# Two-layer transformer block: unit order of the causal attention, and how far ahead the row maxima are taken in the full attention

## The chip, the cores and the metric

One core of a Trainium2 chip runs the kernel, in one launch. The metric is the device time of that launch in microseconds (us); the median of the runs is what is compared. TensorE (PE in the profile) has two clock levels here, 1.2 and 2.4 GHz, and the profile tells which was granted.

## The reference

The input x is 2048 rows of 128. Four blocks follow one another, each added to x and each fed by a layer norm of x: a causal attention, a gated feed-forward network, a full (unmasked) attention, and a mixture of 8 experts of which each row takes 2. What matters here are the two attentions: 16 heads of 8 columns, 2048 queries against 2048 keys.

```python
scores = jnp.einsum('bhsd,bhtd->bhst', q, k) / scale
scores = jnp.where(causal[None, None], scores, -jnp.inf)   # first attention only
attn = jax.nn.softmax(scores.astype(jnp.float32), axis=-1).astype(x.dtype)
out = jnp.einsum('bhst,bhtd->bhsd', attn, v)
```

The softmax subtracts each row's maximum, so the scores are needed twice: once for the maxima of the rows, once, transposed, for the exponentials.

## The kernel before

`attention_phase(nc, k, layer)` is called twice: layer 0 is the causal attention, layer 1 the full one. The 2048 queries are cut into C = 4 chunks of 512, the heads into G = 4 groups of HG = 4. A **unit** is one chunk c with one group g; there are NU = 16. `units` (L310) lists them in order: chunk 0 with its four groups, then chunk 1, 2 and 3. A unit has a step for each block of 128 keys it needs: 16 in the full attention, 4(c + 1) in the causal one. The chunk's own four blocks (its last four steps) are the diagonal: there each next step has 128 columns fewer.

A step of a unit does this. TensorE makes the transposed scores of 4 heads (`scores`, L442) in a ring of three banks; ScalarE takes the exponential of each into `probs` (L539); in a diagonal step POOL zeroes the masked triangle (L508); TensorE multiplies the step before with the values (`values`, L455) into the accumulator bank. When a unit is over, VectorE copies the accumulator to `outT` (`take_acc`, L590), which the values of the next unit wait for.

The maxima must be known before a unit starts, since they enter as extra rows of its query tile `Q`. A **maxima pair**, as `reductions(n)` lists them (two heads of one 128-query tile against up to 512 keys), is a pair of TensorE matmuls (`score_maxima`, L423; on the diagonal also mask matmuls, L430) into one of two buffers of two banks, and one VectorE reduction (`reduce`, L559) that frees it. A causal unit of chunk 0, 1, 2, 3 has 6, 14, 22, 30 pairs, of which 6 are on the diagonal and come last; a full unit has 32, all of 512 keys. After the last pair of a unit VectorE runs three small instructions (`maximum` L565 or L568, `shift_high` L582, `shift_low` L586), TensorE turns the result (`turn_shift`, L408) and ScalarE copies it into `Q` in two instructions (`take_shift`, L524). In a unit's first step the queries of the unit two ahead are built (L398, L400) and copied (L517).

The pairs are done beside other units' steps. `ahead` (L323) says how many of a unit's pairs are done two units ahead: in a causal unit 6 of 8 parts, in a full one 3 of 8 parts. `plan(n)` lays the pairs that unit n carries, the last ones of unit n + 1 and then the first ones of unit n + 2, over the half-steps ("slots") of unit n, in proportion to the slots' columns: each slot issues two scores matmuls, then its maxima, then values. `shift_after` puts the turn for unit n + 1 in the second half of the last but one step, ahead of that slot's maxima, and by the end of that step's first slot all of unit n + 1's pairs have been issued. `segment` gives VectorE the same order. Ahead of unit 0 stands a stretch with no steps, the **lead-in**: all pairs of unit 0, then the first ones of unit 1, then the turn of unit 0:

```python
            for item in first_reductions(0) + last_reductions(0) + first_reductions(1):
                score_maxima(*item)
            turn_shift(0)
            for n in range(NU):
                unit(n)
```

By these rules the causal units 0 to 15 carry 6, 6, 12, 14, 14, 14, 20, 22, 22, 22, 28, 30, 30, 30, 8 and 0 pairs, and the causal lead-in has 10, all on the diagonal. Full units 0 to 13 carry 32 each, unit 14 carries 20, unit 15 none, and the full lead-in has 12 + 20 + 12 = 44.

Of the kernel before, what the change touches and what calls it, by code (L numbers as in the profile page):

```python
# [22 lines left out]
C = S // CW  # L23
TC = CW // P
HG = 4
G = H // HG
# [279 lines left out]
def attention_phase(nc, k, layer):  # L306

    causal = layer == 0
    scale = SCALE0 if causal else SCALE1
    units = [(c, g) for c in range(C) for g in range(G)]  # L310
    NU = len(units)
    steps = [TC * (c + 1) if causal else T for c, g in units]

    def reductions(n):
        c = units[n][0]
        out = [(t, (b,), a, CW, False) for a in range(c if causal else C) for t in range(TC) for b in (0, 1)]
        if causal:
            for t in range(TC):
                out += [(t, heads, c, (t + 1) * P, True) for heads in (((0, 1),) if t < 2 else ((0,), (1,)))]
        return out  # L320

    first_col = lambda n, kt: max(0, kt - TC * units[n][0]) * P if causal else 0
    ahead = [len(reductions(n)) * (6 if causal else 3) // 8 for n in range(NU)]  # L323
    first_reductions = lambda n: [(n, i) for i in range(ahead[n])] if n < NU else []
    last_reductions = lambda n: [(n, i) for i in range(ahead[n], len(reductions(n)))] if n < NU else []
    m_base = [sum(len(reductions(m)) for m in range(n)) for n in range(NU + 1)]
# [44 lines left out]
    with ExitStack() as ctx:  # L371
        sem = lambda s: ctx.enter_context(nc.semaphore(f"{name}_{s}"))
        e_ready, e_done, pv_done, acc_free = sem("e_ready"), sem("e_done"), sem("pv_done"), sem("acc_free")
# [5 lines left out]
        acc = k.bank[7]  # L379
# [167 lines left out]
        def _(dve):  # L547
# [39 lines left out]

            def take_acc(n):
                dve.wait_ge(pv_done, s_base[n + 1])
                dve.tensor_copy(k.outT(n), acc).then_inc(acc_free, 1)  # L590

            def segment(n):
                acc_after = sum(len(slot) for slot in plan(n + 1)[:2]) if 0 <= n < NU - 1 else 0
                follow = [lambda: maximum(n + 2), lambda: shift_high(n + 2), lambda: shift_low(n + 2)] if n + 2 < NU else []
                urgent = len(last_reductions(n + 2))
                todo = last_reductions(n + 2) + first_reductions(n + 3)
                for i in range(len(todo) + 1):
                    if n >= 0 and i == acc_after:
                        take_acc(n)
                    if i >= urgent and follow:  # L600
                        follow.pop(0)()
                    if i < len(todo):
                        reduce(*todo[i])
                for step in follow:
                    step()
# [351 lines left out]
def build(nc, i, out):  # L957

    k = Core()
    with ExitStack() as ctx:  # L960
# [101 lines left out]
        norm_phase(nc, k, "norm0", first=True)  # L1062
        project_phase(nc, k, 0)
        attention_phase(nc, k, 0)
        output_phase(nc, k, 0)
        norm_phase(nc, k, "norm1", have_stats=True)
        ffn_phase(nc, k)
        norm_phase(nc, k, "norm2", loads=k.latent_loads)
        project_phase(nc, k, 1)
        attention_phase(nc, k, 1)  # L1070
        output_phase(nc, k, 1)
        norm_phase(nc, k, "norm3", have_stats=True)
# [78 lines left out]
```

## Time and profile before

| | us |
|---|---|
| median of 3 runs (lowest, highest) | 1884.07 (1877.11, 1885.36) |
| the profiled execution's own time | 1888.39 |
| its span | 1886.5 |
| PE busy | 1735.7 (92%) |
| DVE (VectorE) busy | 1159.0 (61%) |
| ACT (ScalarE) busy | 1157.5 (61%) |
| POOL busy | 81.4 (4%) |

Times in rows are us from the start of the span. "x" is a number of instructions. PE is the matmul side of TensorE, PEld its weight loads; L559 is line 559 of the kernel. PEclk is the granted TensorE clock as a share of 2.4 GHz, so 0.50 is 1.2 GHz throughout. In a table of busy times each row is one stretch: its bounds, its length, and per engine the busy us with the instructions that ran in it. In a timeline a row is a start, a duration, an engine, a line and an instruction, with the idle time ahead of it and who ended it in brackets. In the causal units the VectorE count is the pairs carried plus three or four small instructions.

### The profile page before, as it was taken

The numbers are of one execution on the slowest core, as the hardware profiler recorded it, in microseconds if no ns is written. First come the engines' busy times: TensorE is split into PE (matmuls) and PEld (weight loads), VectorE is DVE, ScalarE is ACT, GpSimd is POOL, SyncE is SP. The second block draws the span as 40 slices with busy tenths as digits, with TensorE's granted clock in tenths as the row PEclk, the third lists the DMA queues.
The fourth block names the chain that finished last, engine by engine and source line by source line (L and its number), as shares of the span: only waits on it lengthen the run. The fifth ranks groups of instructions, "written<-read, shape, count | busy, mean of one in ns | idle before, by whom it ended". The sixth has DMA issues, their size and how long they took to land. (4 is left out here: it accounts for less than half of the span.)

```text
span 1886.5 us, 31101 instructions
## 1 busy us (share of the span) xinstructions
PE 1735.7 (92%) x12744; PEld 799.2 (42%) x12744; DVE 1159.0 (61%) x1566; ACT 1157.5 (61%) x2092; POOL 81.4 (4%) x158
## 2 busy tenths in 40 slices
PE   6889999999998999676999999999999999599999
PEld 3444433433335444332333333333333334467776
DVE  7566677788614110359898899999999852411111
ACT  3446667668784222240788888888888887133433
POOL 3110101000000000020000000000000000000000
PEclk9567788889898999775899999999999999689999
DMA  3100000000000000100000000000000000010000
GB/s 100 62 1 1 1 1 1 1 1 1 1 1 1 1 0 0 53 1 0 1 1 2 1 1 1 2 1 1 2 1 1 2 1 1 1 35 19 14 22 22
DMA packets 16763, 17.07 MB, mean 9 GB/s; under 512 B 2994, under 2 KB 13695, under 8 KB 16127
## 3 DMA queue, kind: packets, MB, share of 16 engines
q1 hardware_dynamic: 16639, 15.32, 2.6%
q8 instruction: 90, 1.47, 0.3%
q14 instruction: 34, 0.28, 0.0%
HBM read 14.26 MB, written 1.05 MB: 8 GB/s over the span
## 5 line engine op out<-in xcount | busy, mean ns | idle before, releaser
L559 DVE TENSOR_REDUCE maxp<-banks 128x2 f32<-128x1024 f32 (+3 forms) x800 | 943.5, 1200 | 214.1 <-PE banks L430 107.9
L539 ACT ACTIVATE probs<-banks 128x512 f32<-128x512 f32 (+3 forms) x1664 | 855.6, 571 | 242.7 <-PE banks L442 220.9
L455 PE MATMUL banks<-probs,V 128*9 128x256 f32 (+3 forms) x6272 | 508.9, 398 | 7.0 <-POOL probs L508 6.1
L442 PE MATMUL banks<-Q,K 64*128 64x512 f32 (+3 forms) x1664 | 466.3, 507 | 27.8 <-ACT Q L524 20.6
L423 PE MATMUL banks<-K,Q 64*128 64x512 f32 (+3 forms) x1664 | 394.3, 453 | 28.8 <-DVE maxp L559 27.9
L442 PEld LDWEIGHTS banks<-Q,K 64*128 64x128 f32 x1664 | 191.5, 194 | 411.1 <-ACT probs L539 305.4
L423 PEld LDWEIGHTS banks<-K,Q 64*128 64x128 f32 x1664 | 188.1, 210 | 81.8 <-DVE maxp L559 64.8
L455 PEld LDWEIGHTS banks<-probs,V 128*9 128x9 f32 x6272 | 93.6, 89 | 257.9 <-ACT probs L539 188.7
L951 DVE SCALAR_TENSOR_TENSOR x<-banks,wts,x 128x128 f32<-128x128 f32 x128 | 36.0, 344 | 198.1 <-PE banks L914 198.1
L939 ACT ACTIVATE work<-banks,eb 128x512 f32<-128x512 f32 x128 | 86.3, 687 | 105.2 <-PE banks L905 102.8
L914 PEld LDWEIGHTS banks<-work 128*128 128x128 f32 x1024 | 118.1, 192 | 11.5 <-issue 11.5
L905 PE MATMUL banks<-xnT,work 128*128 128x512 f32 x256 | 116.8, 605 | 6.5 <-DMA eb<-in_eb 6.5
L914 PE MATMUL banks<-work 128*128 128x128 f32 x1024 | 118.2, 275 | 0.0
L739 PE MATMUL banks<-work,flex 128*128 128x512 f32 x256 | 110.5, 592 | 0.0
L524 ACT ACTIVATE Q<-banks 32x1024 fp32r<-32x1024 f32 x64 | 65.0, 1016 | 64.5 <-PE banks L408 63.5
L777 DVE TENSOR_TENSOR work<-banks,s_rows 128x128 f32<-128x128 f32 x16 | 3.5, 282 | 122.4 <-PE banks L746 122.4
L590 DVE COPY outT<-banks 128x512 f32<-128x512 f32 x32 | 21.8, 683 | 90.2 <-PE banks L455 90.2
L739 PEld LDWEIGHTS banks<-work,flex 128*128 128x128 f32 x256 | 48.7, 190 | 61.2 <-issue 61.2
L508 POOL TENSOR_SCALAR_AFFINE_SELECT probs<-probs 128x256 f32<-128x256 f32 x128 | 52.0, 406 | 490.3 <-ACT probs L539 489.3
L762 ACT ACTIVATE work<-banks,sh 128x512 f32<-128x512 f32 x32 | 22.0, 687 | 82.7 <-PE banks L739 82.7
L905 PEld LDWEIGHTS banks<-xnT,work 128*128 128x128 f32 x256 | 47.9, 195 | 58.3 <-issue 54.9
L132 PE MATMUL banks<-ident,xn 128*128 128x128 f32 x64 | 17.2, 462 | 26.9 <-DVE xn L114 26.9
(126 smaller groups left out, 861.3 us busy)
## 6 DMA issues: line engine op xcount, KB each, us to landing
tables<-in_tables SPq DMA_DIRECT2D x2, 2048.0 KB, 9.7
work<-in_ew SPq DMA_DIRECT2D x16, 256.0 KB, 3.0
flex<-in_h SPq DMA_DIRECT2D x2, 1024.0 KB, 8.1
x<-in_x SPq DMA_DIRECT2D x4, 256.0 KB, 4.3
out<-x SPq DMA_DIRECT2D x4, 256.0 KB, 2.3
cst<-in_consts SPq DMA_DIRECT2D x1, 865.0 KB, 6.1
flex<-in_w SPq DMA_DIRECT2D x3, 256.0 KB, 3.0
flex<-in_w_qk SPq DMA_DIRECT2D x1, 256.0 KB, 5.9
```

The costliest lines, as they stand in the source:

```text
L423: mm = pe.matmul(out, k.Q[rows, n % 3, b, t * P:(t + 1) * P], k.K[rows, 2 * g + b, a * CW:a * CW + w], start=True, stop=True)
L442: mm = pe.matmul(ebank(e)[:, first:CW], k.K[rows, 2 * g + b, kt * P:(kt + 1) * P], k.Q[rows, n % 3, b, first:CW], start=True, stop=True)
L455: mm = pe.matmul(acc[32 * j:32 * j + HD + 1, low:high], k.V9[:, kt, g * HG + j, :], k.probs[:, slot + j, low:high], start=(kt == 0), stop= ...
L508: pool.affine_select(out=tile, in_=tile, compare_op=ALU.is_ge, fill=0.0, base=0, pattern=[[0, 2], [1, P]], channel_multiplier=-1).then_inc ...
L524: copy = act.activation(k.Q[rows, n % 3, :, :], ebank(e)[rows, :].unsqueeze(1).to_broadcast([HALF - SHIFT_ROW, 2, CW]), ACT.Copy)
L539: act.activation(k.probs[:, HG * (s % 2) + j, first:CW], ebank(e)[:, first:CW], ACT.Exp, scale=scale).then_inc(e_done, 1)
L559: dve.tensor_reduce(dst, src, AX.X, ALU.max).then_inc(m_done, 1)
L739: mm = pe.matmul(hb[m % 2][:, :], w[:, b, m * P:(m + 1) * P], src[:, b, :], start=(b == 0), stop=(b == HB - 1))
L905: pe.matmul(ub[m][:, :], k.ew1[:, q, m * P:(m + 1) * P], k.xnT[:, c * CW:(c + 1) * CW], start=True, stop=True).then_inc(up_ready, 1)
L914: mm = pe.matmul(yb[c % 2][:, t * P:(t + 1) * P], k.hid[:, c % 2, b, t * P:(t + 1) * P], k.ew2[:, q, b, :], start=(b == 0), stop=(b == HB ...
L939: act.activation(k.hid[:, c % 2, m, :], ub[m][:, :], ACT.Gelu, bias=k.eb1[:, q, m:m + 1]).then_inc(act_ready, 1)
L951: dve.scalar_tensor_tensor(k.x[:, i, :], yb[c % 2][:, t * P:(t + 1) * P], k.wts[:, i, bass.ds(e, 1)], k.x[:, i, :], ALU.mult, ALU.add).the ...
```

## The change

Two tables of numbers change. The causal units come in two rounds: for each group chunk 1 and then chunk 2, and after these eight units for each group chunk 3 and then chunk 0. The share taken two units ahead becomes 12 of 16 parts in the causal attention (as before) and 3 of 16 in the full one, so 6 of 32 pairs in place of 12. The copy to `outT` is put where the output phase looks for the unit. The number of instructions on every engine stays the same.

```diff
--- before.py
+++ after.py
@@ -307,7 +307,8 @@
 
     causal = layer == 0
     scale = SCALE0 if causal else SCALE1
-    units = [(c, g) for c in range(C) for g in range(G)]
+    orders = ((1, 2), (3, 0)) if causal else ((c,) for c in range(C))
+    units = [(c, g) for order in orders for g in range(G) for c in order]
     NU = len(units)
     steps = [TC * (c + 1) if causal else T for c, g in units]
 
@@ -320,7 +321,7 @@
         return out
 
     first_col = lambda n, kt: max(0, kt - TC * units[n][0]) * P if causal else 0
-    ahead = [len(reductions(n)) * (6 if causal else 3) // 8 for n in range(NU)]
+    ahead = [len(reductions(n)) * (12 if causal else 3) // 16 for n in range(NU)]
     first_reductions = lambda n: [(n, i) for i in range(ahead[n])] if n < NU else []
     last_reductions = lambda n: [(n, i) for i in range(ahead[n], len(reductions(n)))] if n < NU else []
     m_base = [sum(len(reductions(m)) for m in range(n)) for n in range(NU + 1)]
@@ -587,7 +588,7 @@
 
             def take_acc(n):
                 dve.wait_ge(pv_done, s_base[n + 1])
-                dve.tensor_copy(k.outT(n), acc).then_inc(acc_free, 1)
+                dve.tensor_copy(k.outT(units[n][0] * G + units[n][1]), acc).then_inc(acc_free, 1)
 
             def segment(n):
                 acc_after = sum(len(slot) for slot in plan(n + 1)[:2]) if 0 <= n < NU - 1 else 0
```

By the unchanged rules of `plan` the units then carry, in their new order (chunk in brackets): 16 (1), 20 (2), 16 (1), 20 (2), 16 (1), 20 (2), 28 (1), 12 (2), 24 (3), 12 (0), 24 (3), 12 (0), 24 (3), 12 (0), 2 (3), 0 (0). The causal lead-in has 14 + 16 = 30 pairs, the full one 6 + 26 + 6 = 38, and unit 14 of the full attention carries 26. Lines below 311 have numbers one higher after the change.

VectorE at the start of the causal attention, before: `128x2x2` is a reduction over both heads at once (diagonal), `128x2` one head pair.

```order
L548 MEMSET banks 128x512
L559 TENSOR_REDUCE maxp<-banks 128x2x2 x2
L559 TENSOR_REDUCE maxp<-banks 128x2 x4
L565 TENSOR_SCALAR negm<-maxp 128x16
L559 TENSOR_REDUCE maxp<-banks 128x2x2
L582 CAST shiftM<-negm 128x4x2x2
L559 TENSOR_REDUCE maxp<-banks 128x2x2
L586 TENSOR_TENSOR shiftM<-negm,shiftM 128x4x2x2
L559 TENSOR_REDUCE maxp<-banks 128x2 x4
```

The same place now:

```order
L549 MEMSET banks 128x512
L560 TENSOR_REDUCE maxp<-banks 128x2 x8
L560 TENSOR_REDUCE maxp<-banks 128x2x2 x2
L560 TENSOR_REDUCE maxp<-banks 128x2 x4
L569 TENSOR_REDUCE negm<-maxp 128x16
L560 TENSOR_REDUCE maxp<-banks 128x2
L583 CAST shiftM<-negm 128x4x2x2
L560 TENSOR_REDUCE maxp<-banks 128x2
L587 TENSOR_TENSOR shiftM<-negm,shiftM 128x4x2x2
L560 TENSOR_REDUCE maxp<-banks 128x2 x14
L560 TENSOR_REDUCE maxp<-banks 128x2x2 x2
```

Ahead of the lead-in's end there are now 24 reductions over 512 keys beside the diagonal ones of unit 0, and the small diagonal ones of the second unit are gone from it.

VectorE in the full attention, from one unit's three small instructions to the next unit's, before:

```order
L568 TENSOR_REDUCE negm<-maxp 128x16
L559 TENSOR_REDUCE maxp<-banks 128x2
L582 CAST shiftM<-negm 128x4x2x2
L559 TENSOR_REDUCE maxp<-banks 128x2
L586 TENSOR_TENSOR shiftM<-negm,shiftM 128x4x2x2
L559 TENSOR_REDUCE maxp<-banks 128x2 x12
L590 COPY outT<-banks 128x512
L559 TENSOR_REDUCE maxp<-banks 128x2 x18
L568 TENSOR_REDUCE negm<-maxp 128x16
```

and now:

```order
L569 TENSOR_REDUCE negm<-maxp 128x16
L560 TENSOR_REDUCE maxp<-banks 128x2
L583 CAST shiftM<-negm 128x4x2x2
L560 TENSOR_REDUCE maxp<-banks 128x2
L587 TENSOR_TENSOR shiftM<-negm,shiftM 128x4x2x2
L560 TENSOR_REDUCE maxp<-banks 128x2 x6
L591 COPY outT<-banks 128x512
L560 TENSOR_REDUCE maxp<-banks 128x2 x24
L569 TENSOR_REDUCE negm<-maxp 128x16
```

The three small instructions stand six reductions later in a unit: in its slots 26 to 28 in place of 20 to 22.

TensorE in full unit 14, in the last but one step (L442 scores, L423 maxima, L455 values, L408 the turn), before:

```order
L442 MATMUL banks<-Q,K 128x512 x2
L423 MATMUL banks<-K,Q 128x512 x2
L455 MATMUL banks<-probs,V_55 9x256 x4
L442 MATMUL banks<-Q,K 128x512 x2
L423 MATMUL banks<-K,Q 128x512 x4
L455 MATMUL banks<-probs,V_55 9x256 x4
L442 MATMUL banks<-Q,K 128x512 x2
L408 MATMUL banks<-identr,shiftM 128x128 x4
```

and now:

```order
L443 MATMUL banks<-Q,K 128x512 x2
L424 MATMUL banks<-K,Q 128x512 x2
L456 MATMUL banks<-probs,V_55 9x256 x4
L443 MATMUL banks<-Q,K 128x512 x2
L424 MATMUL banks<-K,Q 128x512 x6
L456 MATMUL banks<-probs,V_55 9x256 x4
L443 MATMUL banks<-Q,K 128x512 x2
L409 MATMUL banks<-identr,shiftM 128x128 x4
```

The slot ahead of the turn has three pairs in place of two.

## Rows read from the trace of the kernel before

**Rows 1.** Busy time by stage: the two stretches before the units, and the causal units.

```profile
core 0: us, PE busy (x) PEld busy (x) DVE busy (x) ACT busy (x) POOL busy (x), PEclk, DMA share, GB/s
...
55.80:70.15 14.35, 10.14 (x85) 6.68 (x86) 10.05 (x13) 3.31 (x3) 0.00 (x0) 0.50 0.42 144
70.15:581.10 510.95, 481.33 (x4118) 203.16 (x4113) 329.02 (x338) 351.10 (x698) 51.61 (x127) 0.82 0.00 1
...
849.80:903.20 53.40, 36.03 (x95) 13.90 (x93) 50.28 (x47) 3.34 (x4) 0.00 (x0) 0.50 0.00 0
```

**Rows 2.** Timeline, VectorE, start of the causal attention (start us, us, instruction).

```profile
55.81 0.69 DVE L559 TENSOR_REDUCE maxp<-banks 128x4 f32<-128x512 f32 x1 [3.45 <-PE banks L430]
56.83 5.47 DVE L559 TENSOR_REDUCE maxp<-banks 128x4 f32<-128x1024 f32 x5 [0.32 <-PE banks L430]
...
62.42 0.68 DVE L559 TENSOR_REDUCE maxp<-banks 128x4 f32<-128x512 f32 x1
```

**Rows 3.** Timeline, VectorE, start of the full attention.

```profile
849.84 36.28 DVE L559 TENSOR_REDUCE maxp<-banks 128x2 f32<-128x1024 f32 x32 [3.23 <-PE banks L423]
```

**Rows 4.** Busy time by unit, causal attention, units 1 to 12, 14 and 15.

```profile
85.70:100.10 14.40, 13.67 (x122) 7.06 (x121) 7.15 (x10) 9.40 (x20) 3.25 (x8) 0.70 0.01 2
100.10:121.00 20.90, 18.59 (x128) 8.55 (x126) 14.44 (x16) 9.07 (x21) 3.25 (x8) 0.60 0.00 1
121.00:144.90 23.90, 21.71 (x138) 10.39 (x138) 16.27 (x18) 9.34 (x21) 3.25 (x8) 0.50 0.00 1
144.90:171.50 26.60, 25.19 (x218) 11.04 (x218) 16.82 (x18) 18.14 (x37) 3.25 (x8) 0.76 0.00 1
171.50:198.30 26.80, 25.39 (x218) 10.89 (x216) 16.83 (x18) 18.06 (x36) 3.25 (x8) 0.75 0.01 2
198.30:228.30 30.00, 27.75 (x216) 11.94 (x214) 23.40 (x24) 18.03 (x37) 3.25 (x8) 0.78 0.00 1
228.30:261.20 32.90, 30.05 (x238) 13.12 (x235) 25.44 (x26) 18.07 (x37) 3.25 (x8) 0.75 0.00 0
261.20:297.50 36.30, 34.99 (x316) 14.64 (x314) 26.32 (x26) 26.67 (x53) 3.25 (x8) 0.83 0.01 2
297.50:334.30 36.80, 35.48 (x318) 14.95 (x314) 26.55 (x26) 26.65 (x52) 3.25 (x8) 0.82 0.01 2
334.30:373.60 39.30, 36.48 (x328) 15.78 (x325) 32.15 (x32) 26.82 (x53) 3.25 (x8) 0.88 0.00 1
373.60:413.30 39.70, 36.59 (x330) 15.19 (x328) 34.50 (x34) 26.32 (x52) 3.25 (x8) 0.91 0.01 1
413.30:457.60 44.30, 42.93 (x412) 17.33 (x409) 35.92 (x34) 35.28 (x69) 3.25 (x8) 0.92 0.00 1
...
502.40:543.40 41.00, 38.79 (x361) 14.73 (x359) 10.06 (x12) 33.48 (x67) 3.25 (x8) 0.90 0.01 1
543.40:581.10 37.70, 35.56 (x302) 12.49 (x301) 0.69 (x1) 31.17 (x64) 2.85 (x7) 0.91 0.00 1
```

**Rows 5.** Busy time of steps: unit 5, unit 12, and a full-attention unit's first two.

```profile
171.50:181.80 10.30, 10.30 (x56) 4.53 (x54) 6.32 (x8) 5.54 (x11) 0.00 (x0) 0.50 0.01 2
427.60:444.80 17.20, 17.20 (x170) 6.02 (x168) 17.16 (x17) 15.20 (x28) 0.00 (x0) 1.00 0.00 1
1122.10:1129.00 6.90, 6.62 (x46) 2.41 (x44) 5.29 (x6) 5.20 (x11) 0.00 (x0) 1.00 0.00 0
```

**Rows 6.** Busy time by unit, full attention, units 5 and 14.

```profile
1122.10:1165.20 43.10, 42.32 (x386) 15.19 (x384) 39.48 (x37) 37.54 (x69) 0.00 (x0) 1.00 0.01 1
1510.10:1553.00 42.90, 40.79 (x356) 14.72 (x354) 25.73 (x25) 36.14 (x66) 0.00 (x0) 0.96 0.00 1
```

**Rows 7.** Timeline, TensorE, end of unit 14 of the full attention.

```profile
1547.81 0.63 PE L408 MATMUL banks<-identr,shiftM 128*128 128x128 f32 x4 [1.69 <-DVE shiftM L586]
```

**Rows 8.** Timeline, VectorE, end of unit 4 of the full attention.

```profile
1113.02 3.68 DVE L559 TENSOR_REDUCE maxp<-banks 128x2 f32<-128x1024 f32 x3
```

**Rows 9.** Timeline, TensorE, the same stretch.

```profile
1116.43 0.66 PE L408 MATMUL banks<-identr,shiftM 128*128 128x128 f32 x4
```

## The prediction

> **What bounds the kernel now.** I read the busy times by stage first, then those of each causal unit, then the timelines at the starts and ends of units. Three stretches matter. The causal units take 511 us; TensorE is busy in 481 of them, but at a mean clock of 0.82, and ScalarE in 351 and VectorE in 329, so no engine is full throughout [rows 1]. The two lead-ins are VectorE's alone: in the full one it works 50.28 of 53.4 us while the clock stands at 0.50, that is at 1.2 GHz, and ScalarE has 3.3 us of work [rows 1]. One reduction over 2 x 512 keys costs 36.28 / 32 = 1.134 us there, back to back, TensorE at 1.2 GHz notwithstanding [rows 3]. The reader is to see that a pair done in a lead-in is paid in full, and a pair done in a unit only in part.
>
> How large that part is stands in the table by unit [rows 4]. Chunk 1 with 14 pairs takes 26.6 and 26.8 us, with 20 pairs 30.0, with 22 pairs 32.9. Chunk 2 takes 36.3 and 36.8 with 22, 39.3 with 28, 39.7 with 30. Chunk 3 takes 44.3 with 30 and 41.0 with 8. So a pair costs 0.55 to 1.5 us in chunk 1, 0.42 in chunk 2 and 0.16 in chunk 3. The reason is in the steps: at the higher clock, two pairs a step fill VectorE just as they fill TensorE (seven steps in 17.2 us, VectorE busy 17.16 [rows 5]), so a second pair is nearly free and a third costs a whole reduction. Each unit also has its start at 1.2 GHz: the first two steps of unit 5 take 10.3 us, at 0.50 [rows 5], and the mean clock of a unit grows with its length, from 0.5 to 0.7 in chunk 0 to about 0.9 in chunk 3 [rows 4].
>
> **The causal lead-in** has 30 pairs in place of 10: 24 pairs over 512 keys come in, four diagonal ones of the old second unit go. Coming in: 24 x 1.134 = 27.2 us. Going: the first six diagonal pairs ran from 55.81 to 62.30 [rows 2], 1.08 us each, so four are 4.3 us. Net +22.9 us. TensorE does not matter, since it ran the same kind of pairs at 1.2 GHz in the full lead-in and kept VectorE supplied. Nothing else runs then, so all of it lies on the path. Bounds: +21.6 if every one of the net 20 pairs costs 1.08, +25.1 if a reduction costs the 1.23 us it takes inside a unit (3.68 us for three [rows 8]: 24 x 1.23 - 4.3). I stay at 1.134, since it comes from the other lead-in.
>
> **The causal units** lose those 20 pairs (258 in place of 278), but the pairs are dealt out otherwise. Each new unit is priced by its old kin, from rows 4:
> - chunk 1 with 16 pairs, three times: 26.7 + 2 x 0.55 = 27.8; two steps have a third pair, one of them early, so 28.0. Together 84.0.
> - the last chunk-1 unit, with 28: 32.9 with 22, and its slots hold two or three pairs, so VectorE decides: six more at about 1.0, 39 (36.2 at 0.55 each; 41.6 at the 1.45 a pair seen between 20 and 22).
> - chunk 2 with 20, three times: between 35.7 (two pairs fewer at 0.42) and 36.5 (none saved); 36.2 each, 108.6.
> - chunk 2 with 12: 32.4 by 0.42 a pair; but old unit 14, with 8 pairs, still stood 7.5 us above ScalarE's work (41.0 against 33.48), which would give 26.7 + 7.5 = 34.2. I take 34.2, the closer kin in pairs.
> - chunk 3 with 24, three times: 44.3 - 6 x 0.16 = 43.3; each now follows a chunk-0 unit, whose clock is poor, so 44.0. Together 132.0. The last, with 2 pairs: 41.0 - 6 x 0.16 = 40.0.
> - chunk 0 with 12, three times: old unit 2, also with 12, took 20.9; 21.0 each, 63.0. The last, with none, and with no queries or turn to copy: 14.4 with 6 pairs less 3.2 us of copies and the pairs' waits, 10.5 (8.5 to 12).
>
> The sum is 84.0 + 39 + 108.6 + 34.2 + 132.0 + 40.0 + 63.0 + 10.5 = 511.3 us against 510.95 before: +0.3. The 20 pairs that left are eaten by the uneven deal: a unit of 28 pairs with only eight steps, and chunk-3 units that could hide 30 pairs for 0.16 us each and get 24. With each item at its own bound the sum could be some 12 us off either way.
>
> **The full attention.** The lead-in has 38 pairs in place of 44: 6 x 1.134 = 6.8 us saved, fully, since VectorE is the only one working there [rows 1, 3]. Units 0 to 13 still carry one pair a slot, so their 43.1 us [rows 6] should stay. What moves in them is VectorE's three small instructions, from slots 20 to 22 to slots 26 to 28, closer to the turn in slot 29. Is there room? The three reductions from 1113.02 on serve slots 26 to 28, so the second ends at about 1115.5 [rows 8]. The small ones cost about 0.4 us together (50.28 us busy in the full lead-in less 44 x 1.134 [rows 1]), so the shift is ready at 1115.9 and the turn runs at 1116.43 [rows 9]: 0.5 us of room, and I cost it at nothing. Behind a late turn stand that slot's maxima and values, and ScalarE's copy into Q, so it would be felt. Unit 14 carries 26 pairs in place of 20, three of them in the slot before the turn where there were two. TensorE already waits 1.69 us there for VectorE [rows 7]; one more reduction makes it 1.1 us longer. The other five pairs have half-empty slots: unit 14 took 42.9 us with that wait, 41.2 without, against 43.1 for a full unit of which 1.4 is ScalarE's copying of queries (37.54 - 36.14 [rows 6]); 12 pairs cost 0.5, so six cost 0.3. In all -6.8 + 1.1 + 0.3 = -5.4 us. The copy to outT under its new index costs the same.
>
> **Sum:** +22.9 + 0.3 - 5.4 = +17.8 us. On the profiled execution's 1888.39 that is 1906.2; this execution is 4.3 above the median of the three runs, so the median becomes 1884.1 + 17.8 = 1902 us. No change that is smaller than 0.5%, 9.4 us, can be told from none here.
>
> **The rivals.**
> - *The clock holds across the units' ends, and it gets faster.* The first two steps of a unit took 10.3 us at 1.2 GHz [rows 5]; two such steps at 2.4 GHz, in the full attention, took 6.9. So each of the 15 changes of unit costs about 3.4 us by the clock. If the new neighbours (short beside long) keep TensorE denser, 17.8 / 3.4, or six of them, bring it level, and nine bring it under -0.5%. With ten: -34, 1868 us. For it: units 11 and 12, the densest in pairs, have the best clocks, 0.91 and 0.92. Against it: the last slots of every unit, where it thins out, are dealt as before, and 12 or 24 pairs are no denser than 22 or 30.
> - *The same, inside 0.5%.* Pairs leave causal units where they cost 0.55 to 1.5 each, and my additions for the deal are too dear: the units take 499 in place of 511. Then 1884.1 + 22.9 - 12 - 5.4 = 1890 us.
> - *Slower still, by the chunk-0 units.* A chunk-0 unit with 12 pairs stays at 1.2 GHz throughout, as old unit 3 did with 14 (23.9 us, 0.50 [rows 4]): +2.9 each, three times; and the chunk-3 unit behind starts with that clock, +2 each, four times. 1902 + 17 = 1919 us.
> - *The turn in the full attention is late.* The 0.5 us of room is not there; the wait is at most one reduction, 1.13 us, in 14 units: +16, 1918 us.
>
> In the skill's words there is another way to see the first rival. The Trainium skill (TensorE: Matmul & The Clock Gate, "Why this matters for your kernels") tells to keep TensorE free of long idle gaps between bursts of matmuls, so that it holds its full clock. By that rule alone the causal units would run at 2.4 GHz, since in unit 12 TensorE is idle for 44.3 - 42.9 = 1.4 us in all [rows 4], and the sum would be the 1868 us of the first rival or less. The trace does not follow the rule read so: that unit's clock was 0.92.
>
> **How the numbers follow.** The forecast's own case, within about 12 us of 1902, gets 0.52; the clock holding 0.12; the cheap deal 0.18; the chunk-0 units 0.13; the late turn 0.05. The range of 1882 to 1921 takes in the cheap deal with its spread below and both slower rivals above, and leaves out the clock rival. Slower by over 0.5%: 0.49 of the forecast's case, and the two slower rivals, 0.67. Within 0.5%: 0.18 and the rest of the forecast's case, 0.21. Faster: 0.12. The change does do what it says: the order of instructions shows it.
>
> **What would show it.** The causal lead-in, from the first reduction to the first exponential, should grow from 14.3 us to 37; the full one shrink from 53.4 to about 46.6; the causal units, first exponential to last, stay near 511, with a unit of chunk 1 at 39 us and chunk-0 units at 21; a full unit stay at 43.1; the wait ahead of the turn in full unit 14 be 2.8 us. The forecast is wrong if the causal units' mean clock rises well above 0.82, or if they take under 500 us.

## The result, and the profile after

| | before | changed |
|---|---|---|
| median of 12 runs each (lowest, highest), us | 1877.4 (1853.7, 1886.1) | 1888.7 (1881.4, 1904.0) |
| ratio, 95% interval | | 1.0099 [1.006, 1.0137] |
| a second comparison, 35 and 12 runs: medians, us | 1880.0 | 1888.5 |
| ratio, 95% interval | | 1.0076 [1.0042, 1.011] |
| profiled execution's own time, span, us | 1888.4, 1886.5 | 1888.9, 1887.0 |

A ratio is the time of the kernel named over the time of the kernel before, so over 1 is slower. The changed kernel is 0.8 to 1.0% slower, some 14 to 19 us by the ratios and 11.3 and 8.5 us by the medians; the forecast was +17.8 us. The ratios leave out, as slow, the runs over 1.5% above the fastest of their kernel, which here takes runs from the kernel before alone; with these counted, and without one run of 2802.9 us, the means differ by 13.0 and 11.9 us. The forecast had started from the median of three runs, 1884.1, which twelve runs put at 1877.4, so that 1888.7 stands 13 us under the 1902 forecast, inside the range. The kernel before scatters more than the changed one: its lowest run is 24 us under its median, the changed kernel's 7. The first profiled execution of the kernel before (1888.4) was slower than all twelve of its timed runs, which is why two profiles taken one of each differ by 0.5 us only. The traces are read here for how the time is made up, stage by stage, and the timed runs for the sum.

By stage, the changed kernel (bounds in us, length, busy us with instruction counts for PE, PEld, DVE, ACT and POOL, then the clock as a share of 2.4 GHz); the rows answer to [rows 1]:

```profile
core 0: us, PE busy (x) PEld busy (x) DVE busy (x) ACT busy (x) POOL busy (x), PEclk, DMA share, GB/s
...
55.80:93.60 37.80, 25.97 (x112) 11.87 (x112) 33.65 (x33) 3.56 (x4) 0.00 (x0) 0.50 0.15 54
93.60:590.70 497.10, 464.29 (x4100) 199.78 (x4098) 307.12 (x318) 350.19 (x699) 51.61 (x127) 0.85 0.00 1
...
858.50:905.10 46.60, 31.24 (x83) 12.16 (x81) 43.50 (x41) 3.34 (x4) 0.00 (x0) 0.50 0.00 0
```

The causal lead-in went from 14.3 us (first reduction to first exponential) to 37.4, the full one from 53.4 to 46.6, both at 1.2 GHz as before. The causal units went from 510.95 to 497.1 us, and their mean clock from 0.82 to 0.85. The lead-in's VectorE timeline answers to [rows 2, 3]:

```profile
56.20 9.80 DVE L560 TENSOR_REDUCE maxp<-banks 128x2 f32<-128x1024 f32 x9 [3.89 <-PE banks L424]
66.66 5.47 DVE L560 TENSOR_REDUCE maxp<-banks 128x4 f32<-128x1024 f32 x5 [0.66 <-PE banks L431]
...
74.70 15.91 DVE L560 TENSOR_REDUCE maxp<-banks 128x2 f32<-128x1024 f32 x14
```

Fourteen reductions over 512 keys follow one another in 15.91 us, 1.136 each: the price taken from the full lead-in.

The causal units of the changed kernel, twelve of the sixteen: units 0, 1, 3, 5, 6, 7, 8, 9, 10, 12, 14 and 15, of chunks 1, 2, 2, 2, 1, 2, 3, 0, 3, 3, 3 and 0. They answer to [rows 4]:

```profile
93.60:120.10 26.50, 25.40 (x232) 12.45 (x232) 17.75 (x19) 18.06 (x37) 3.25 (x8) 0.80 0.01 2
120.10:155.70 35.60, 33.86 (x294) 13.40 (x294) 24.64 (x24) 26.62 (x52) 3.25 (x8) 0.85 0.00 1
...
184.00:215.50 31.50, 29.61 (x296) 11.79 (x292) 24.40 (x24) 26.30 (x52) 3.25 (x8) 1.00 0.01 1
...
242.40:276.50 34.10, 32.34 (x296) 12.65 (x294) 24.65 (x24) 26.54 (x52) 3.25 (x8) 0.90 0.00 1
276.50:313.10 36.60, 30.00 (x245) 12.55 (x241) 32.04 (x32) 17.92 (x37) 3.25 (x8) 0.86 0.00 1
313.10:348.10 35.00, 32.71 (x322) 14.63 (x319) 13.60 (x16) 25.91 (x53) 3.25 (x8) 0.88 0.01 2
348.10:392.90 44.80, 43.11 (x370) 17.26 (x370) 30.00 (x28) 35.28 (x69) 3.25 (x8) 0.88 0.00 1
392.90:414.00 21.10, 18.75 (x164) 10.06 (x162) 13.02 (x16) 9.38 (x20) 3.25 (x8) 0.64 0.00 1
414.00:455.10 41.10, 39.01 (x372) 15.24 (x370) 29.78 (x28) 34.95 (x69) 3.25 (x8) 1.00 0.00 1
...
477.70:522.70 45.00, 43.31 (x370) 17.43 (x370) 30.02 (x28) 35.29 (x68) 3.25 (x8) 0.88 0.01 1
...
543.80:581.10 37.30, 34.96 (x321) 13.26 (x319) 3.69 (x6) 33.19 (x67) 3.25 (x8) 1.00 0.01 2
581.10:590.70 9.60, 8.54 (x62) 2.73 (x61) 0.69 (x1) 5.97 (x16) 2.85 (x7) 0.64 0.00 0
```

What to see is the clock column. Three units stand at 1.00, the second chunk-2 unit (31.5 us), the second chunk-3 unit (41.1) and the last chunk-3 unit (37.3); no unit of the kernel before does. Where a chunk-2 unit has lost its clock at the start (0.85) it takes 35.6 for the same 20 pairs; and unit 12, with the same work as unit 10, takes 45.0 at 0.88 for 41.1. Holding the clock is worth some 4 us to a unit here.

The end of the full attention, units 14 and 15, and TensorE's two waits in unit 14; they answer to [rows 6, 7]:

```profile
1511.00:1556.00 45.00, 42.24 (x372) 14.96 (x374) 32.87 (x31) 36.30 (x66) 0.00 (x0) 0.95 0.00 1
1556.00:1592.70 36.70, 35.87 (x310) 12.36 (x310) 0.69 (x1) 33.65 (x64) 0.00 (x0) 0.97 0.01 1
```

```profile
1547.04 0.50 PE L424 MATMUL banks<-K,Q 64*128 64x512 f32 x2 [0.72 <-DVE maxp L560]
...
1550.12 0.64 PE L409 MATMUL banks<-identr,shiftM 128*128 128x128 f32 x4 [1.60 <-DVE shiftM L587]
```

Unit 14 went from 42.9 to 45.0 us. With three pairs in the slot ahead of the turn TensorE waits twice for VectorE: 0.72 us for a free buffer, then 1.60 for the shift, 2.3 together for 1.7 before. Unit 14 up to its turn and the first 5 us of unit 15, in the kernel before and then in the changed one:

```profile
1510.10:1547.80 37.70, 35.60 (x322) 12.84 (x321) 25.73 (x25) 31.94 (x60) 0.00 (x0) 1.00 0.00 1
1553.00:1558.00 5.00, 4.84 (x41) 1.59 (x40) 0.69 (x1) 4.35 (x9) 0.00 (x0) 1.00 0.02 3
```

```profile
1511.00:1550.10 39.10, 36.42 (x334) 12.95 (x333) 32.87 (x31) 32.19 (x60) 0.00 (x0) 1.00 0.00 1
1556.00:1561.00 5.00, 4.64 (x30) 1.15 (x30) 0.69 (x1) 4.09 (x8) 0.00 (x0) 0.77 0.01 3
```

Up to the turn the unit grew by 1.4 us. Another 0.7 came behind the turn and 0.9 in unit 15, which began at a lower clock than before.

In units 0 to 13 of the full attention nothing changed: 43.1 us each. The last small instruction and the turn, in VectorE's and TensorE's timelines; they answer to [rows 8, 9]:

```profile
1116.62 0.18 DVE L587 TENSOR_TENSOR shiftM<-negm,shiftM 128x16 fp32r<-128x16 f32 x1
```

```profile
1117.47 0.66 PE L409 MATMUL banks<-identr,shiftM 128*128 128x128 f32 x4
```

The shift is ready at 1116.8, the turn runs at 1117.47: 0.67 us of room, where the forecast had 0.5.

### The profile page after: what moved, and what is told of

Same layout as the page of the kernel before. It is cut to its first block and busy times, and to the rows that moved or that the text cites. A ratio compares the mean times of both kernels' runs of the same rounds, so it can differ in the third digit from the quotient of the medians.

```text
span 1887.0 us, 31101 instructions
## 1 busy us (share of the span) xinstructions
PE 1726.6 (92%) x12744; PEld 795.0 (42%) x12744; DVE 1163.6 (62%) x1566; ACT 1156.7 (61%) x2092; POOL 81.4 (4%) x158
## 5 line engine op out<-in xcount | busy, mean ns | idle before, releaser
L560 DVE TENSOR_REDUCE maxp<-banks 128x2 f32<-128x1024 f32 (+2 forms) x800 | 947.9, 1200 | 231.9 <-PE banks L424 118.4
L540 ACT ACTIVATE probs<-banks 128x512 f32<-128x512 f32 (+2 forms) x1664 | 854.9, 571 | 229.9 <-PE banks L443 209.2
L443 PE MATMUL banks<-Q,K 64*128 64x512 f32 (+2 forms) x1664 | 465.8, 500 | 30.1 <-ACT Q L525 21.8
L424 PE MATMUL banks<-K,Q 64*128 64x512 f32 (+1 forms) x1664 | 397.2, 452 | 33.8 <-DVE maxp L560 33.0
L525 ACT ACTIVATE Q<-banks 32x1024 fp32r<-32x1024 f32 x64 | 65.0, 1016 | 81.8 <-PE banks L409 80.8
L518 ACT ACTIVATE Q<-banks 128x512 fp32r<-128x512 f32 x64 | 36.5, 608 | 9.4 <-PE banks L401 9.0
```

The lines of the kernel that those rows point to most:

```text
L424: mm = pe.matmul(out, k.Q[rows, n % 3, b, t * P:(t + 1) * P], k.K[rows, 2 * g + b, a * CW:a * CW + w], start=True, stop=True)
L443: mm = pe.matmul(ebank(e)[:, first:CW], k.K[rows, 2 * g + b, kt * P:(kt + 1) * P], k.Q[rows, n % 3, b, first:CW], start=True, stop=True)
L518: act.activation(k.Q[:, n % 3, b, :], ebank(e), ACT.Copy).then_inc(e_done, 1)
L525: copy = act.activation(k.Q[rows, n % 3, :, :], ebank(e)[rows, :].unsqueeze(1).to_broadcast([HALF - SHIFT_ROW, 2, CW]), ACT.Copy)
L540: act.activation(k.probs[:, HG * (s % 2) + j, first:CW], ebank(e)[:, first:CW], ACT.Exp, scale=scale).then_inc(e_done, 1)
L560: dve.tensor_reduce(dst, src, AX.X, ALU.max).then_inc(m_done, 1)
```

## The experiments

The rival theories after these two profiles: **A**, the causal units' time depends on whether TensorE's clock falls at a unit's start, and that differs between executions by chance; **B**, the new order itself keeps the clock up; and for the sum, whether the lead-in is what costs, or the mix of units. Each kernel's time is compared with the kernel before, run on the same chip in turn with it.

**rep_before and rep_after: both kernels once more, unchanged.**

> The kernel before, unchanged, for a second profile. Theory A (the time of a causal unit depends on whether TensorE's clock falls at its start, and that differs between executions of one kernel): the list of units whose mean clock is 1.00 differs from the first profile's, where none of the 16 was, and the causal units together take 490 to 511 us. Theory B (the new order keeps the clock up, the old one does not): again no unit of chunk 1, 2 or 3 at 1.00, and 508 to 513 us together. Both: lead-ins of 14.3 and 53.4 us again.

> The changed kernel, unchanged, for a second profile. Theory A: other units than 3, 10 and 14 have a clock of 1.00, and the causal units together take 490 to 511 us. Theory B: units 3, 10 and 14 at 1.00 again, and 495 to 499 us together. Both: lead-ins of 37.8 and 46.6 us again.

Measured: own times 1876.4 and 1884.7 us. The causal units of either, first of the kernel before, then of the changed one:

```profile
72.10:575.30 503.20, 473.56 (x4117) 199.68 (x4112) 329.18 (x338) 350.40 (x698) 51.60 (x127) 0.83 0.00 1
```

```profile
96.70:586.90 490.20, 458.51 (x4100) 198.59 (x4098) 306.77 (x318) 349.89 (x698) 51.87 (x127) 0.86 0.01 1
```

Lead-ins were 14.3, 53.3 and 37.4, 46.6, as expected (the 37.8 was counted from 0.4 us ahead of the first reduction). In the second profile of the kernel before, two units stood at 1.00 that had not (unit 1, 11.1 us for 14.4, and unit 13, 41.6 for 44.8); chunk 2 and chunk 1 read as before. That is A, for those two. But in the changed kernel all of units 1, 3 and 5, of chunk 2, now stood at 0.99 to 1.00 with 31.5 to 31.7 us, and units 10 and 14 again at 1.00. Over the two profiles a chunk-2 unit held its clock in four of eight cases, in the kernel before in none of eight. So both theories hold in part: the fall at a unit's start is not fixed, and the new order does avoid some. In the profiles of the experiments below that share these orders the count goes on alike: over four profiles of the new order units 1, 3 and 5 held it in ten of twelve cases, and over four of the old order no chunk-2 unit did in sixteen.

What differs can be looked for in the second profile of the changed kernel. Last two steps of a chunk-1 unit, then of a chunk-2 unit, then the first 6.8 us of the unit behind each:

```profile
117.80:123.20 5.40, 4.65 (x66) 2.66 (x64) 1.23 (x1) 4.30 (x11) 1.85 (x5) 1.00 0.01 3
149.30:154.70 5.40, 4.11 (x54) 2.18 (x52) 1.52 (x2) 4.29 (x10) 1.90 (x5) 1.00 0.00 0
...
123.20:130.00 6.80, 6.67 (x60) 2.93 (x62) 5.69 (x7) 5.31 (x11) 0.00 (x0) 1.00 0.00 0
154.70:161.50 6.80, 6.80 (x55) 3.97 (x50) 4.04 (x5) 4.33 (x8) 0.00 (x0) 0.53 0.00 0
```

Both ends have the same 5.4 us, but the chunk-1 unit's has a pair behind the turn (TensorE busy 4.65, VectorE 1.23 for one reduction), while the chunk-2 unit's has no pair (4.11). Behind the first the clock stays 1.00, behind the second it is 0.53. In either end TensorE's longest wait is for ScalarE's copy of the shift (L525):

```profile
121.72 0.62 PE L443 MATMUL banks<-Q,K 64*128 64x128 f32 x2 [0.53 <-ACT Q L525]
...
153.26 0.62 PE L443 MATMUL banks<-Q,K 64*128 64x128 f32 x2 [1.19 <-ACT Q L525]
```

In the second stretch TensorE is idle for 1.3 us in all, and the clock falls. The Trainium skill (TensorE: Matmul & The Clock Gate, "Why this matters for your kernels") warns of long idle gaps between bursts; here the clock fell with no gap longer than 1.19 us.

The busy time of the end does not decide alone. In the first profile of the changed kernel the end of unit 0 is the same to 0.01 us, and the clock behind it falls all the same:

```profile
114.70:120.10 5.40, 4.66 (x64) 2.64 (x64) 1.22 (x1) 4.29 (x10) 1.86 (x5) 1.00 0.01 3
120.10:126.90 6.80, 6.80 (x44) 3.73 (x42) 4.49 (x5) 4.61 (x9) 0.00 (x0) 0.59 0.00 0
```

So the thin end goes with the fall, and for one and the same work there is chance in it.

**order_only: the new unit order alone**, the full attention with 12 of 32 pairs ahead.

```diff
-    ahead = [len(reductions(n)) * (12 if causal else 3) // 16 for n in range(NU)]
+    ahead = [len(reductions(n)) * (12 if causal else 6) // 16 for n in range(NU)]
```

> The new unit order in the causal attention, the full attention as before. My theory: the causal lead-in costs +23 us, the causal units give back 0 to 14, so +9 to +23 against the kernel before; the full attention takes what it did (53.4 us of lead-in, 43.1 a unit, 42.9 for unit 14). Rival (the units gain as much as the lead-in loses, and the slowdown seen comes from the full attention): within 5 us of the kernel before.

Measured: 1888.7 us against 1881.4, ratio 1.0045 [1.0016, 1.0073], +3 to +14 us. Its causal units:

```profile
94.90:584.80 489.90, 458.31 (x4100) 198.88 (x4099) 306.70 (x318) 349.74 (x699) 51.61 (x127) 0.86 0.01 1
```

A lead-in of 37.4, units of 489.9, and in the full attention the 53.3 us and 43.1 a unit of the kernel before. The order alone makes the kernel slower, by just under the +9 us that were the least expected. The interval alone does not exclude the rival's 5 us; its cause, a slowdown from the full attention, is not there in the trace.

**ahead_only: the new share alone**, in the old order.

```diff
-    ahead = [len(reductions(n)) * (6 if causal else 3) // 8 for n in range(NU)]
+    ahead = [len(reductions(n)) * (12 if causal else 3) // 16 for n in range(NU)]
```

> The old unit order, and 6 in place of 12 of 32 pairs two units ahead in the full attention. My theory: lead-in 53.4 to 46.6 us, unit 14 from 42.9 to 45.0, so -4 to -6 us. Rival (the late small instructions delay the turn in units 0 to 13, or the clock takes the gain back): 0 or slower, with a full unit above 43.3 us.

Measured: 1872.1 us against 1881.4, ratio 0.9934 [0.9892, 0.9977]. The full lead-in:

```profile
850.10:896.70 46.60, 31.23 (x83) 12.15 (x81) 43.47 (x41) 3.39 (x4) 0.00 (x0) 0.50 0.00 0
```

46.6 us, full units at 43.1, unit 14 at 45.4, unit 15 at 36.9 for 35.8: by the trace -6.7 and +3.5 for the units together. The share is a gain, as forecast. The timed gain is 12 us by the ratio, at least 4.3 by the interval, where the trace gives 3.2: its size is not explained.

**ahead5: 5 of 32 pairs ahead in the full attention**, old order.

```diff
-    ahead = [len(reductions(n)) * (6 if causal else 3) // 8 for n in range(NU)]
+    ahead = [len(reductions(n)) * (24 if causal else 5) // 32 for n in range(NU)]
```

> The old unit order; in the full attention 5 of 32 pairs are taken two units ahead, so VectorE's three small instructions come one slot later still than in the changed kernel. My theory (the changed kernel has about 0.5 us of room ahead of the turn): one reduction more than uses it up, TensorE waits about 0.7 us for the shift in each of units 0 to 13, a full unit takes 43.8 us, the lead-in 45.5: +1 to +5 us in all. Rival (the turn has room of a slot or more): a full unit stays at 43.1, and the kernel is 3 to 5 us faster than before.

Measured: ratio 0.999 [0.9947, 1.0033]. The last small instruction, the turn of one unit, and one whole full unit:

```profile
1110.32 0.17 DVE L586 TENSOR_TENSOR shiftM<-negm,shiftM 128x16 fp32r<-128x16 f32 x1
```

```profile
1110.64 0.63 PE L408 MATMUL banks<-identr,shiftM 128*128 128x128 f32 x4 [0.69 <-ACT probs L539]
```

```profile
1117.30:1160.70 43.40, 42.30 (x386) 15.20 (x384) 39.76 (x36) 37.59 (x69) 0.00 (x0) 1.00 0.01 1
```

The room is gone: the shift is ready at 1110.49, the turn runs at 1110.64, TensorE having been idle for 0.69 us ahead of it. That is the wait expected, but a full unit takes 43.4 for 43.1, so less than half of it comes through. The row names ScalarE's exponential as what ended that wait, but the turn's first weight load starts 0.11 us behind the end of the shift, and again in the next unit (1153.87 and 1153.98), so it was the shift. By the trace the units 0 to 13 cost some 3 us more, units 14 and 15 another 3, and the lead-in (45.4 us) saves 7.9; the timed runs resolve no difference. So the room was less than one reduction, not a slot, and 6 of 32 stands near its edge.

**dense: the kernel before with wider diagonal scores.** In the diagonal steps TensorE makes all 512 columns; only the needed ones are read.

```diff
-                mm = pe.matmul(ebank(e)[:, first:CW], k.K[rows, 2 * g + b, kt * P:(kt + 1) * P],
-                               k.Q[rows, n % 3, b, first:CW], start=True, stop=True)
+                mm = pe.matmul(ebank(e)[:, 0:CW], k.K[rows, 2 * g + b, kt * P:(kt + 1) * P],
+                               k.Q[rows, n % 3, b, 0:CW], start=True, stop=True)
```

> The kernel before, where the scores of the diagonal steps are made over all 512 columns though only the needed ones are read: more TensorE work in a unit's last steps, nothing else. Theory (the clock falls at a unit's end because TensorE thins out in its last steps): units 4 to 15 keep a clock of 1.00, each chunk-1, 2 or 3 unit is 3 to 5 us shorter, the causal units take 455 to 475 us in place of 503 to 511. Rival (the idle time around the turn sets it, whatever the columns): clocks as before and 1 us longer per unit, +5 to +15 us.

Measured: 1847.4 us against 1876.5, ratio 0.9858 [0.982, 0.9896]: 27 us faster. Units 4, 8 and 12, of chunks 1, 2 and 3, and all causal units together:

```profile
136.80:159.30 22.50, 21.20 (x220) 9.07 (x220) 16.17 (x18) 17.72 (x37) 3.25 (x8) 1.00 0.00 1
245.20:277.30 32.10, 30.94 (x315) 12.41 (x312) 26.10 (x26) 26.47 (x52) 3.25 (x8) 1.00 0.01 1
386.50:428.50 42.00, 40.98 (x412) 16.22 (x409) 35.90 (x34) 35.13 (x69) 3.25 (x8) 1.00 0.01 1
70.30:548.40 478.10, 447.60 (x4118) 181.70 (x4113) 327.32 (x338) 349.04 (x698) 51.63 (x127) 0.93 0.01 1
```

Unit 4 takes 22.5 us for 26.6, unit 8 32.1 for 36.3, unit 12 42.0 for 44.3 [rows 4]. The clock of all units is 0.93 for 0.82, and they take 478.1 us. Work that nobody reads made the kernel faster, so the clock that it held was worth at least 27 us there, and the rival (5 to 15 us slower) falls. Thin last steps have a part in the fall, in this order; that they alone decide is not shown. Not all ends held: units 5, 6, 7, 11, 13 and 15 still dipped, so the expected 455 to 475 us were just missed.

**ends: two chunk-0 units first, two last**, the rest of the changed kernel.

```diff
-    orders = ((1, 2), (3, 0)) if causal else ((c,) for c in range(C))
-    units = [(c, g) for order in orders for g in range(G) for c in order]
+    chunks = (0, 0, 1, 1, 1, 1, 2, 2, 2, 2, 3, 3, 3, 3, 0, 0) if causal else sorted(list(range(C)) * G)
+    units = [(c, chunks[:n].count(c)) for n, c in enumerate(chunks)]
```

> The changed kernel with another causal order: two chunk-0 units first, then chunks 1, 2, 3, then the other two chunk-0 units. Lead-in theory (a pair there costs its whole 1.13 us): lead-in back to 14.3 us, causal units 500 to 506 by the prices of the units, 8 to 12 us faster than the kernel before, 20 or more faster than the changed one. Rival (the changed kernel's loss is in its mix of units, not in the lead-in): no faster than the kernel before.

Measured: 1871.5 us against 1876.5, ratio 0.9981 [0.9947, 1.0015]. One row of its causal lead-in, and its units:

```profile
59.03 5.47 DVE L560 TENSOR_REDUCE maxp<-banks 128x4 f32<-128x1024 f32 x5 [0.32 <-PE banks L431]
```

```profile
72.30:575.20 502.90, 473.24 (x4118) 199.11 (x4116) 328.61 (x338) 350.45 (x699) 51.60 (x127) 0.83 0.00 1
```

The lead-in is 14.3 us again, with 502.9 us of units as the prices of [rows 4] gave. Against the changed kernel's two ratios that is 1.0 to 1.2% less, some 18 to 22 us, for 23 us of lead-in (the ratios come from different comparisons). It is not resolved from the kernel before; the 8 to 12 us gain expected against it is not confirmed. The run does not part the two theories by itself, since this edit takes away the long lead-in and most of the new mix at once, and "no faster than before" is what the rival said too. What speaks against the rival are the stages: in every profile of the new order the units took less than in the old one, and the lead-in 23.1 us more.

**mix_ends: chunks 1 and 2 in turn, between the same ends.** The same edit with `(0, 0, 1, 2, 1, 2, 1, 2, 1, 2, 3, 3, 3, 3, 0, 0)`.

> As the last, with chunks 1 and 2 in turn between the chunk-0 units and chunk 3. If chunk-2 units keep the clock because each follows a chunk-1 unit with 16 pairs (as in both profiles of the changed order: 31.5 us each), three of them take 31.5 here too, the causal units take 494 to 500 us with a lead-in of 14.3: 14 to 20 us faster than the kernel before. If it is chance: chunk-2 units at 36, as fast as the last kernel or slower by up to 5, since its second unit carries 20 pairs in 4 steps.

Measured: 1869.3 us, ratio 0.9974 [0.9945, 1.0004].

```profile
71.00:570.30 499.30, 464.91 (x4118) 196.44 (x4115) 329.44 (x338) 349.74 (x699) 51.61 (x127) 0.86 0.01 1
```

Units 3 and 5, of chunk 2, took 31.6 and 31.5 us at 0.99 and 1.00, unit 7 34.1. So two of the three chunk-2 units behind a chunk-1 unit with 16 pairs held their clock here too, which speaks against mere chance (in the changed kernel's first profile only one of three did, whatever the expectation says; in its second all three). But unit 1, of chunk 0 with 20 pairs, took 27.0 us, and the whole is as fast as the last kernel: 0.26% or 5 us faster than the kernel before, not resolved, where 14 to 20 were expected. Most of the new mix is here, with the short lead-in, and the loss is gone.

**after_again: the changed kernel, timed again.**

> The changed kernel once more, to see how well the sum of its halves holds: the new order alone came out 0.45% slower, the new share alone 0.66% faster. If the halves add up: within 0.5% of the kernel before, some 3 us faster than the order alone. If they do not (the first comparison gave 1.0% slower): 0.5 to 1.4% slower again. In its profile a lead-in of 37.4, causal units of 490 to 497 with two or more chunk-2 units at 31.5 us.

Measured: 1888.5 us, ratio 1.0076. The halves do not add up: +0.45% and -0.66% would be level, and the changed kernel is 0.76% slower. Its median is that of the order alone (1888.7), so the 3 us that the share gives by the trace are not seen in it. Part of the misfit lies in what the halves were compared with: they shared one set of 23 runs of the kernel before with a mean of 1880.0 us, where the sets of the other comparisons have 1875.0 to 1877.2, which may make either half look some 4 us too fast. Its profile had a lead-in of 37.4, units of 496.7, and units 1, 3 and 5 at 0.99 or 1.00 with 31.5 us again.

**after_dense: the changed kernel with wider diagonal scores.**

> The changed kernel with the diagonal scores made over all 512 columns, as in the dense variant of the kernel before, which took 478 us of causal units and was 1.4% faster. If the changed order's saving in the units is mostly the clock (chunk-2 units at 31.5 for 36.3), there is little left of it once the clock is held anyway: causal units of 465 to 478, lead-in 37.4, and 8 to 20 us slower than the dense variant. If its saving is of another kind, the units come down by the full 14 to 20 us, to 458 to 464, and it is level with the dense variant or faster.

Measured: 1889.9 us, ratio 1.0081 [1.0047, 1.0115]: no gain over the changed kernel. All units, then units 6 and 7:

```profile
95.70:590.70 495.00, 467.62 (x4100) 196.35 (x4098) 306.95 (x318) 350.31 (x698) 51.62 (x127) 0.87 0.01 1
274.00:312.70 38.70, 33.82 (x247) 14.63 (x243) 32.15 (x32) 18.18 (x37) 3.25 (x8) 0.74 0.00 1
312.70:350.90 38.20, 36.25 (x322) 15.56 (x319) 13.60 (x16) 26.17 (x52) 3.25 (x8) 0.79 0.01 2
```

The units took 495 us, outside both expectations, and the kernel is some 42 us slower than the dense variant of the old order, where 8 to 20 were expected. Units 1, 3, 5, 10, 12 and 14 stood at 0.99 or 1.00, but units 6 and 7 took 38.7 and 38.2 at 0.74 and 0.79. Unit 6 had 38.3 us at 0.74 in two profiles of the new order without the wider scores as well (rep_after, order_only), so the wider scores did not help it; unit 7 took 34.6 to 35.0 without them. Where the clock falls all the same, the added columns may have to be paid; that was not tested by itself. So the wider scores are no remedy that carries over, and the theory that thin ends alone decide is too simple.

**mix_ends_dense: mix_ends with wider diagonal scores.**

> The order with two chunk-0 units at either end and chunks 1 and 2 in turn, 6 of 32 pairs ahead in the full attention, and diagonal scores over all 512 columns. Sum of the parts: 7 to 12 us from the order, 25 from the clock, if they do not overlap: up to 35 us faster than the kernel before (1842). If both live off the same clock: 25 to 28 us faster (1850).

Measured: 1865.3 us, ratio 0.995 [0.9917, 0.9983]; neither sum came about.

```profile
71.90:576.00 504.10, 473.26 (x4118) 196.98 (x4115) 330.39 (x338) 349.81 (x698) 51.88 (x127) 0.87 0.00 1
```

504.1 us of units for 499.3 without the wider scores, in one execution each: units 0 and 1, with 12 and 20 pairs in chunk 0, stood at 1.2 GHz throughout and took 23.2 and 30.4 us.

**late_pairs: pairs held back for a unit's last three half-steps**, in the kernel of ahead_only.

```diff
+            if causal and len(todo) - urgent >= 5:
+                enough = min(enough, len(todo) - max(0, min(3, len(widths) - 1 - slot)))
             if slot == len(widths) - 1:
                 enough = len(todo)
```

> The old order with 6 of 32 ahead in the full attention; in each causal unit that carries enough non-urgent pairs, one pair is held back for each of the last three half-steps. Theory (TensorE's thin last steps make the clock fall): filling them with pairs holds it as the wider scores did, in units 7 to 14 above all: chunk-2 and chunk-3 units at 1.00, causal units 475 to 495 us. Rival (the clock is held, but VectorE's reductions now run into the next unit's first pairs and cost it back): clocks up, causal units 500 us or more.

Measured: 1861.4 us, ratio 0.9925 [0.9888, 0.9962]; one of the ten runs, at 2576.5 us, is far out.

```profile
70.00:566.70 496.70, 463.79 (x4117) 194.78 (x4112) 327.01 (x338) 349.67 (x698) 51.62 (x127) 0.87 0.00 1
```

Units 5, 9 and 14 stood at 1.00 (22.7, 32.5 and 38.3 us), the others dipped; 496.7 us of units for 511.4 in its parent's profile, so between the two expectations. Against the parent's ratio of 0.9934 no further gain is resolved. Filling the thin end helps the clock of some units and is no switch.

## Why the prediction came out, step by step

**The sign held**, with +17.8 us forecast and 14 to 19 measured by the two ratios, 12 to 13 by the means of all runs. That the size came so close is in part luck. Of its steps, the two lead-ins were right by their own numbers, unit 14 was a little too cheap, and the causal units were mis-sized. By its own sign the forecast's case was wrong ("if they take under 500 us"): all four profiles of the new order have under 500. The rival of the cheap deal, 499 us of units and 1890 in all, is closer to the 490 to 497 us and the 1888.7 found, if not by its reason alone.

- *The causal lead-in*: +22.9 forecast, +23.1 measured in each of four profiles of the new order. The price of 1.134 us a pair, read from the full lead-in, was met at 1.136. In `ends` and `mix_ends` the lead-in is 14.3 us again, and the loss is gone.
- *The full lead-in*: -6.8 forecast, -6.7 measured. The full units stayed at 43.1, with 0.67 us of room for 0.5; `ahead5` shows that one reduction more uses it up.
- *Unit 14 of the full attention*: I added 1.1 us of wait and 0.3 for pairs. Up to the turn the unit did grow by 1.4, but by another split: the wait ahead of the turn was 1.60 us, not the 2.8 said, and with the new wait for a buffer the two rose by 0.6. What the forecast left out is the clock behind the turn: +0.7 there and +0.9 in unit 15. The full attention gave about -3.5 by the traces, for -5.4.
- *The causal units* are the step that was mis-sized: "+0.3" for their sum, 511.3 us. Four profiles of the new order gave 497.1, 490.2, 489.9 and 496.7, mean 493.5; four of the old order 511.0, 503.2, 511.4 and 511.6, mean 509.3. So they gave back 16 us by these means, which is too much, as told below. Chunk 2 was priced at 108.6 + 34.2 = 142.8 and took 136.2 in the first profile, chunk 1 at 123.0 and took 118.3, chunk 3 at 172.0 and took 168.2; chunk 0 at 73.5 and took 74.4. The failing thought was to read the price of each new unit off its old kin with the old kin's clock in it. I had the clock's price, 3.4 us a change of unit (some 4 by the rows now), and gave its holding 0.12; it came for three to five changes of fifteen, which is less than the six that would have made the kernel level. At 4 us each, an estimate, three make 12 us and five 20, of the 13.9, 20.8, 21.1 and 14.3 us by which the four profiles lie under the first one of the kernel before (3, 5, 5 and 3 units held). That first rival was so partly true, with the forecast's sign intact because the lead-in is larger.

**How the sums meet, and what stays open.** By these profiles the change should cost 23.1 - 15.8 - 3.5, some 4 us, and the timed runs say 8.5 to 11.3 by the medians, 12 to 13 by the means of all runs and 14 to 19 by the ratios. The profiled executions account for most of this. Three of the four of the old order stand at the upper end of their kernels' runs: 1888.4 is above all twelve of the kernel before, `ahead_only` (1882.5) is the third highest of twelve and `ahead5` (1883.6) the highest of ten. The fourth (1876.4) is near the means of the kernel before (1875.0 to 1880.0), and its units took 503.2 us. Against that one the new order's mean of 493.5 gives back 9.7 us, and the sum is 23.1 - 9.7 - 3.5, some 10 us. So the units were mis-sized by about 10 us, not 16, though one profile is little to go by. The kernel before also has runs down to 1854, of which none was profiled, while the changed kernel never fell under 1881. It is not settled why the two halves, timed apart, do not quite add up to the whole, nor what decides whether the clock holds behind a given unit.

Clear of noise, `dense` was 1.4% faster than the kernel before, in the old order only; `late_pairs` (0.75%), `ahead_only` (0.66%) and `mix_ends_dense` (0.5%) were faster by less.

## What to carry to other kernels

Work moved ahead of a pipeline's first step is paid in full on the engine that does it, so an order that starts with large units must win that back elsewhere; price the lead-in first. When a unit's time is read off a similar one, ask what clock that one ran at: here some 4 us hung on whether it held at a change of unit. More TensorE work in a unit's last steps was worth more than a better balance in the old order and nothing in the new one, so it must be tried in each order anew. And before two profiles are compared, see where each execution lies among its kernel's timed runs.

## What was not expected of the hardware

Matmul columns that nobody reads made the kernel before 1.4% faster: the mean clock over the causal units rose from 0.82 to 0.93, and the units fell from 503 to 512 us down to 478. In one profile the clock fell behind a stretch of 5.4 us in which TensorE was busy for 4.11, and held behind one with 4.65; in another it fell behind one with 4.66. The end of unit 9 in the kernel before had 4.65 too and one reduction, and the clock had already begun to fall in it:

```profile
328.90:334.30 5.40, 4.65 (x54) 2.50 (x53) 1.22 (x1) 3.95 (x10) 1.63 (x4) 0.90 0.01 3
```

The runs of one kernel differ with the clock too: of 29 runs of the kernel before the fastest, 1858.1 us, had a mean clock of 0.915 and the slowest, 1886.2, 0.898.
